# A recommendation tower: products of a unit in one block, and an eleventh embedding table on chip in units 1 to 4

**Profile.** One profiled execution on the slowest core, in us unless ns is written; L12 is line 12 of the kernel. 1 busy time (PEld: TensorE's weight loads), 2 busy tenths in 40 slices (PEclk: granted clock), 3 DMA queues, 4 the chain that ended last, 5 costly groups with the idle time before them and its releaser, 6 DMA issues.

```text
span 363.9 us, 9804 instructions
## 1 busy us (share of the span) xinstructions
PE 330.6 (91%) x4178; PEld 311.3 (86%) x4178; DVE 247.8 (68%) x298; ACT 210.5 (58%) x282; POOL 246.4 (68%) x262
## 2 busy tenths in 40 slices
PE   0886769889999999999999999999999999989976
PEld 0876659789899989999899989999899889978974
DVE  4999717993589546993589547993589537970324
ACT  3699395534857375654856275644856375649222
POOL 5777777777777777777777777777777777770000
PEclk9999999999999999999999999999999999999989
DMA  7999325543256325463265425462256325320310
GB/s 209 369 339 274 98 52 154 149 102 87 67 146 177 109 54 139 109 174 77 68 154 150 129 55 146 100 180 75 70 153 187 90 54 152 92 59 11 92 35 1
DMA packets 32522, 44.93 MB, mean 123 GB/s; under 512 B 18935, under 2 KB 20607, under 8 KB 32478
## 3 DMA queue, kind: packets, MB, share of 16 engines
q1 hardware_dynamic: 23368, 25.95, 25.0%
q0 software_dynamic: 8192, 16.79, 18.0%
q10 hardware_dynamic: 918, 1.56, 1.4%
HBM read 38.07 MB, written 6.20 MB: 122 GB/s over the span
## 4 chain that ended last, share of the span: by engine, by line
PE 39%; DVE 37%; issue 9%; ACT 6%; DMA 5%; ACTq 1%; SPq 1%; DVEq 0%
DVE hot L717 31%; PE ps_gram L472 14%; PE ps_mix L490 5%; PE ps_feat L452 5%; PE ps_feat L453 4%; DMA held_raw<-in_held 4%; PE ps_mix L524 3%; PE ps_feat L438 3%; ACT feat L608 2%; DVE z_l L762 2%; DMA products_dram<-gram 2%; DVE held_l L702 2%; PE ps_mix L529 1%; PE ps_feat L490 1%; DVE h_l L755 1%
## 5 line engine op out<-in xcount | busy, mean ns | idle before, releaser
L412 POOL DMA_INDIRECT emb<-in_tbl,idx x256 | 245.8, 960 | 80.5 <-issue 76.8
L717 DVE TENSOR_TENSOR hot<-ids_row,ps_rows 128x1024 fp32r<-128x1024 int32 x160 | 185.4, 1211 | 15.4 <-PE ps_feat L453 11.1
L452 PE MATMUL ps_feat<-hot,held_h 128*128 128x256 f32 x640 | 163.1, 293 | 16.3 <-DVE held_l L698 10.2
L608 ACT COPY feat<-ps_feat 128x512 f32<-128x512 f32 x104 | 125.5, 1221 | 72.1 <-PE ps_feat L438 37.6
L453 PE MATMUL ps_feat<-hot,held_l 128*128 128x256 f32 x640 | 157.6, 284 | 0.0
L452 PEld LDWEIGHTS ps_feat<-hot,held_h 128*128 128x128 f32 x640 | 123.1, 192 | 19.6 <-issue 15.2
L453 PEld LDWEIGHTS ps_feat<-hot,held_l 128*128 128x128 f32 x640 | 123.4, 193 | 0.0
L472 PEld LDWEIGHTS ps_gram<-feat 128*54 128x54 f32 x2048 | 54.8, 130 | 13.5 <-issue 8.1
L472 PE MATMUL ps_gram<-feat 128*54 128x54 f32 x2048 | 59.9, 215 | 5.1 <-ACT feat L608 3.6
L438 PE MATMUL ps_feat<-ident,emb 128*128 128x128 f32 x256 | 39.9, 279 | 2.4 <-DMA emb<-in_tbl,idx 2.4
L623 ACT COPY gram<-ps_gram 119x432 f32<-119x432 f32 x64 | 34.9, 546 | 9.6 <-PE ps_gram L472 8.3
(11 more groups left out here) (105 smaller groups left out, 258.2 us busy)
## 6 DMA issues: line engine op xcount, KB each, us to landing
ids_row<-in_ids_h SPq DMA_DIRECT2D x40, 256.0 KB, 4.6
products_dram<-gram SPq DMA_DIRECT2D x30, 189.0 KB
emb<-in_tbl,idx POOLq DMA_INDIRECT x256, 3.0
held_raw<-in_held SPq DMA_DIRECT2D x8, 512.0 KB, 10.6
z_raw<-products_dram SPq DMA_DIRECT2D x84, 26.0 KB
held_raw<-in_held ACTq DMA_DIRECT2D x2, 512.0 KB, 4.6
dense<-in_dense_t SPq DMA_DIRECT2D x8, 128.0 KB
w1z_raw<-in_W_top SPq DMA_DIRECT2D x3, 234.0 KB
```

The lines of the kernel that those rows point to most:

```text
L412: pool.indirect_dma_start(emb[:, h, f, :], None, table, bass.IndirectOffsetOnAxis(ap=idx[:, i * UNIT + h, f:f + 1].bitcast(u32), axis=0),) ...
L452: nc.tensor.matmul(dst, held_h[:, o, c, :], hot[:, n % 2, c, :], start=c == 0, stop=False)
L608: nc.scalar.copy(feat_v[:, f, b], src).then_inc(act_out, 1)
L717: nc.vector.tensor_tensor(hot[:, n % 2, chunks, :], bass.AP(ids_row, (n % SLOTS) * UC, [[SLOTS * UC, HR], [0, PC], [1, UC]]), row_nums[:, ...
```

**Timings so far.**

| what | value |
|---|---|
| time, median of 3 runs | 364.57 us (364.22 to 366.21) |
| profiled execution: span | 363.9 us |
| TensorE (PE) busy | 330.6 us, 91% |
| GpSimd (POOL) busy | 246.4 us, 68%; 256 gathers, 245.8 us, and 76.8 us of issue between them |
| VectorE (DVE) busy | 247.8 us, 68%; one-hots 185.4 us |
| ScalarE (ACT) busy | 210.5 us, 58% |
| first and last start of a gather | 4.2 and 326.8 us |
| TensorE transposes of gathered rows | 256, 39.9 us busy, 2.4 us of waiting for gathers |
| longest single wait of TensorE | 10.2 us, for the first tables to be split |

**Reference program.**

```python
e = jnp.stack([tbl_0[ids[:, 0]], ..., tbl_25[ids[:, 25]]], axis=1)       # (2048, 26, 128)
combined = jnp.concatenate([e, r_dense_x[:, None, :]], axis=1)           # (2048, 27, 128)
interact = jnp.einsum('bfd,bgd->bfg', combined, combined)
z = interact[:, TRIU_I, TRIU_J]                                          # (2048, 351)
h = jnp.concatenate([z, r_dense_x], axis=1)                              # (2048, 479)
h = jnp.maximum(h @ W_top1 + b_top1, 0.0)                                # 512 wide
h = jnp.maximum(h @ W_top2 + b_top2, 0.0)                                # 256 wide
y = h @ W_top3                                                           # (2048, 1)
```

**Patch.** The order changes in every unit but the first: all transposes of both tiles now stand among the tables, z and layer 1 stand earlier, layer 2 follows, then all eight batches of products in one block, and layer 3 behind them. A table of 1250 rows (10 chunks) is loaded as an eleventh table. In units 1 to 4 its feature comes from one-hots, and its two gathers and two transposes are left out; in units 0, 5, 6 and 7 it is still gathered. The one-hots lie in a ring of four pieces of four chunks, freed piece by piece, where it was two whole tables. The scratch space of the gathers' descriptors is 4096 bytes of a partition instead of the default.

```diff
+    EXTRA = NH
+    EC = often.shape[1] // D
+    PC = 4
+    PIECES = HC // PC
+    HOTS = 4
+    OFTEN = EXTRA_UNITS
...
+    def tables_of(i):
+        return list(range(NH)) + ([EXTRA] if i in OFTEN else [])
+
+    def pieces_of(o):
+        chunks = EC if o == EXTRA else HC
+        return [(c, min(PC, chunks - c)) for c in range(0, chunks, PC)]
+
+    def bank_count(i, w):
+        first, count = BANKS[w]
+        return count - 1 if i in OFTEN and first + count == NG else count
...
-        for step in merged((rows[:NB], 0.05, 0.8), (tables, 0, 1), ([("dense", 0)], 0.6, 0.8), (z, 0.58, 0.64),
-                           (l1, 0.74, 1)):
+        first_rows, other_rows = (rows[:NB], rows[NB:]) if later else (rows[:NB], [])
+        for step in merged((first_rows, 0.05, 0.5 if later else 0.8), (other_rows, 0.5, 1), (tables, 0, 1),
+                           ([("dense", 0)], 0.6, 0.8), (z, 0.5, 0.56), (l1, 0.6, 0.92)):
             found.append(step)
-            if step[0] == "held" and step[1] + 2 < NH:
-                found += [("hot", (step[1] + 2, q)) for q in range(PIECES)]
-        found += merged((rows[NB:], 0, 1), (gram[:HALF], 0.1, 1), (l2, 0, 0.7), (following[:PIECES], 0, 1))
-        return found + [("parts", 0)] + merged((gram[HALF:], 0, 1), (l3, 0, 0.1), (following[PIECES:], 0, 1))
+            if step[0] == "held" and step[1] + 2 < len(tables):
+                found += hot_steps(step[1] + 2)
+        if later:
+            found += merged((l2, 0, 1), (following[:PIECES], 0, 1))
+            return found + [("parts", 0)] + merged((gram, 0, 1), (following[PIECES:], 0, 1)) + l3
+        found += merged((rows[NB:], 0, 1), (gram[:HALF], 0.1, 1), (following[:PIECES], 0, 1))
+        return found + [("parts", 0)] + merged((gram[HALF:], 0, 1), (following[PIECES:], 0, 1))
...
-        hot = sb("hot", [HR, 2, HC, UC], f32r)
+        hot = sb("hot", [HR, HOTS, PC, UC], f32r)
...
+            often_h = sb("often_h", [HR, EC, D], f32r)
+            often_raw, often_l = raw_and_low("often_l", [HR, EC, D])
...
             def table(i, o):
...
+                for q, (first, count) in enumerate(pieces):
+                    n = hot_nth[i, o, q]
+                    pe.wait_ge(hot_made, n + 1)
+                    for c in range(count):
+                        moving = hot[:, n % HOTS, c, :]
+                        ends = q == len(pieces) - 1 and c == count - 1
+                        nc.tensor.matmul(dst, high[:, first + c, :], moving, start=q == 0 and c == 0, stop=False)
+                        ins = nc.tensor.matmul(dst, low[:, first + c, :], moving, start=False, stop=ends)
+                    ins.then_inc(hot_used, 1)
...
             def one_hot(i, o, q):
...
-                    reached(dve, hot_used, n - 1)
...
+                reached(dve, hot_used, n - HOTS + 1)
...
+                        if OFTEN and i == 1 and k == (NH - 1, 0):
+                            dve.wait_ge(often_high, 1)
+                            nc.vector.tensor_tensor(often_l[:], often_raw[:], often_h[:].bitcast(fp32), ALU.subtract
+                                                    ).then_inc(often_split, 1)
...
+EXTRA_UNITS = (1, 2, 3, 4)
...
-    nc = _bacc.Bacc("TRN2", target_bir_lowering=False, num_devices=1)
+    nc = _bacc.Bacc("TRN2", target_bir_lowering=False, num_devices=1, dynamic_dma_scratch_size=4096)
```

More of the change, by code:

```diff
@@ L28, in pairs, with dlrm_tower_kernel @@
     return out
-def dlrm_tower_kernel(nc, x_t, ids_g, ids_h, gathered, held, w1, b1, w2, b2, w3, out):
+def dlrm_tower_kernel(nc, x_t, ids_g, ids_h, gathered, held, often, w1, b1, w2, b2, w3, out):
     fp32 = mybir.dt.float32
@@ L39, in dlrm_tower_kernel @@
     UC = x_t.shape[1]
-    UNITS, NH = ids_h.shape[0], ids_h.shape[1] // UC
+    UNITS, NH = ids_h.shape[0], ids_h.shape[1] // UC - 1
     D = gathered[0].shape[1]
@@ L67, in dlrm_tower_kernel @@
     HC = held.shape[1] // (NH * D)
-    PIECES = 2
-    PC = HC // PIECES
-    SLOTS = NH
+    EC = often.shape[1] // D
+    PC = 4
+    PIECES = HC // PC
+    SLOTS = NH + 1
     PER_ROW = 2
@@ L75, in dlrm_tower_kernel, with is_last @@
     NB = len(BANKS)
-    NP = -(-NH // 2)
     RING = 3
     GRING = 2
-    assert UNIT == 2 and N1 == 4 and N2 == 2 and NH % 2 == 0
-    assert ZC * ZR == PAIRS and HR == 128 and PC * PIECES == HC and NH % PER_ROW == 0 and GB * M <= BANK
+    HOTS = 4
+    OFTEN = EXTRA_UNITS
+    assert UNIT == 2 and N1 == 4 and N2 == 2 and NH % PER_ROW == 0
+    assert ZC * ZR == PAIRS and HR == 128 and PC * PIECES == HC and GB * M <= BANK
+    assert min(OFTEN, default=2) >= 1
+    def is_last(j):
+        return j == UNITS - 1
     def merged(*spans):
@@ L88, in dlrm_tower_kernel, with hot_steps, steps @@
     HELD_BACK = [("l1", n) for n in range(N1)] + [("l2", n) for n in range(N2)]
-    def steps(later, last=False):
+    def tables_of(i):
[6 more added lines that the diff above has]
+        return count - 1 if i in OFTEN and first + count == NG else count
+    def hot_steps(o):
+        return [("hot", (o, q)) for q in range(len(pieces_of(o)))]
+    def steps(i):
+        later, last = i > 0, is_last(i)
         rows = [("rows", w) for w in range(UNIT * NB)]
-        tables = [("held", o) for o in range(NH)]
+        tables = [("held", o) for o in tables_of(i)]
         gram = [("gram", b) for b in range(BATCHES)]
@@ L130, in dlrm_tower_kernel @@
-    GV = sum(products_by_vector(b) for b in range(BATCHES))
-    GA = BATCHES - GV
+            if step[0] == "held" and step[1] + 2 < len(tables):
[5 more added lines that the diff above has]
+        return found + [("parts", 0)] + merged((gram[HALF:], 0, 1), (following[PIECES:], 0, 1))
@@ new lines, in dlrm_tower_kernel, with closes_bank @@
+    plan = [steps(i) for i in range(UNITS)]
+    def closes_bank(o):
+        return o % 2 == 1 or o == EXTRA
+    ring_nth = {}
+    copy_nth = {}
+    hot_nth = {}
+    for i in range(UNITS):
+        for kind, k in plan[i]:
+            if kind == "rows":
+                ring_nth[i, kind, k] = len(ring_nth)
+                copy_nth[i, kind, k] = len(copy_nth)
+            elif kind == "dense":
+                copy_nth[i, kind, k] = len(copy_nth)
+            elif kind == "held":
+                if k % 2 == 0:
+                    ring_nth[i, kind, k // 2] = len(ring_nth)
+                if closes_bank(k):
+                    copy_nth[i, kind, k // 2] = len(copy_nth)
+                for q in range(len(pieces_of(k))):
+                    hot_nth[i, k, q] = len(hot_nth)
@@ L133, in dlrm_tower_kernel, with pieces_by, last_piece @@
+    ring_bank = {n: bank for bank, n in ring_nth.items()}
+    def pieces_by(i):
+        return sum(len(pieces_of(o)) for u in range(i) for o in tables_of(u))
+    def last_piece(i, o):
+        return hot_nth[i, o, len(pieces_of(o)) - 1]
     ctx = ExitStack()
@@ L164, in dlrm_tower_kernel @@
         ident = sb("ident", [128, 128], fp32)
-        row_ids = sb("row_ids", [HR, HC], i32)
+        row_ids = sb("row_ids", [HR, HC + EC], i32)
         ids_row = sb("ids_row", [128, SLOTS, UC], i32)
-        hot = sb("hot", [HR, 2, HC, UC], f32r)
+        hot = sb("hot", [HR, HOTS, PC, UC], f32r)
         late = {}
@@ L177, in dlrm_tower_kernel @@
             late_at += 4 * math.prod(shape[1:])
-        assert late_at <= placed_at["hot"] + 4 * 2 * HC * UC
+        assert late_at <= placed_at["hot"] + 4 * HOTS * PC * UC
         held_h = sb("held_h", [HR, NH, HC, D], f32r)
         held_raw, held_l = raw_and_low("held_l", [HR, NH, HC, D])
+        if OFTEN:
+            often_h = sb("often_h", [HR, EC, D], f32r)
+            often_raw, often_l = raw_and_low("often_l", [HR, EC, D])
         feat = sb("feat", [128, UC, F], fp32)
@@ L211, in dlrm_tower_kernel @@
         ps_raw = [banks[0:HR, :, :].rearrange("p n d -> p (n d)") for banks in (ps_mix, ps_gram)]
-        row_nums = ps_rows[0:HR, 0, 0:HC].bitcast(i32)
+        row_nums = ps_rows[0:HR, 0, 0:HC + EC].bitcast(i32)
         first_ids_in = sem("first_ids_in")
@@ L216, in dlrm_tower_kernel @@
         rows_in = [[sem(f"rows_in{h}_{w}") for w in range(NB)] for h in range(UNIT)]
-        ids_row_in = [sem(f"ids_row_in{p}") for p in range(NH // PER_ROW)]
+        ids_row_in = [sem(f"ids_row_in{p}") for p in range(NH // PER_ROW + 1)]
         dense_in = sem("dense_in")
@@ L226, in dlrm_tower_kernel @@
         held_split = sem("held_split")
+        often_in = sem("often_in")
+        often_high = sem("often_high")
+        often_split = sem("often_split")
         raw_copied = sem("raw_copied")
@@ L234, in dlrm_tower_kernel @@
         act_out = sem("act_out")
-        dve_out = sem("dve_out")
         gram_done = sem("gram_done")
         gram_act = sem("gram_act")
-        gram_dve = sem("gram_dve")
         gram_stored = sem("gram_stored")
@@ L262, in copied_out @@
         def copied_out(eng, i, *bank):
[L263 to L266, removed]
+            eng.wait_ge(act_out, copy_nth[i, *bank] + 1)
```

(119 more changed lines are left out.)

**Estimate beforehand.** The prediction took TensorE to bound the middle of the run and summed 364.6 + 8.4 + 1 - 3 - 2.2 + 2.5 = 371.3 us. It forecast 371 us, between 363.5 and 377 us.

**Effect.** The edit cost 5.1% of the run time.

The changed kernel takes 384.05 us (median of 4 runs, 382.18 to 384.61); the kernel before took 365.0 us beside it (median of 4). The ratio is 1.0512, with a 95% interval of 1.0454 to 1.0569: slower by about 19 us. The profiled execution has a span of 380.3 us, against 363.9 us before.

What follows compares the result with a forecast made beforehand.

Steps and rivals of the forecast that it cites:

- The direction, slower: Whole kernel: predicted slower than the kernel before, with chance 0.72, against 0.16 for faster and 0.12 for the same.
- GpSimd, ScalarE and VectorE have room: Middle of the run, 205 to 245 us: TensorE is busy for 39.42 of 40 us, the other three are not full.
- may save 0.5 us of small waits in each of six units, 3 us: Six units: undivided products and finer one-hot buffers may cut small waits by 0.5 us each, 3 us in all.
- The table's matmuls, 2.1 us in a unit, 8.4 us in all: Units 1 to 4: 20 added matmuls cost 2.4 us each, less 0.3 us for two transposes; 8.4 us in all.
- The last unit, 2.2 us back: Last unit, 33.4 us before: with its gathers early it loses 2.2 us.
- Stalls on z, 2.5 us: Pair products through DRAM: wanted some 2 us sooner and stored behind the previous unit's output; 2.5 us over the run.
- Unit 1, 1 us for splitting the weights and the new table: Unit 1: VectorE also has the weights and the new table to split, which adds 1 us.
- The strongest way to the other side: If GpSimd's pace holds the units, block order and freed gathers return over 8.4 us: 361 us; chance of faster 0.16.

**Why the prediction was wrong.**

The main cause of the 19 us is that the new order makes pairs of tables open on a feature bank (one of three pieces of PSUM in which TensorE leaves features until ScalarE has copied them) that is still being copied out. With two blocks of transposes between the starts of two pairs and three banks taken in turn, the next pair gets the bank that the pair before it has just closed. TensorE waited 16.6 us for it, in 19 places. With the bank closed longest ago taken instead, and nothing else altered, these waits were 1.1 us and the kernel took 368.2 us against 367.9 us of the kernel before on that chip (ratio 0.9993, 0.9915 to 1.007, against 1.0512 with banks in turn). The direction, slower, was forecast; the forecast of 371.3 us, at most 377 us, was too low by 13 us.

Of the 16.4 us between the two profiles, 11.0 us lie in units 2 to 4 of the eight units of samples (with the table), 3.9 us in units 5 and 6 (without), 3.1 us in unit 0, 0.7 us in unit 1 and 1.3 us in the last unit; 3.6 us came back behind the last products.

- **The step that failed** is the reading that "GpSimd, ScalarE and VectorE have room" and that the order, with finer buffers, "may save 0.5 us of small waits in each of six units, 3 us". ScalarE did have room, 23 us busy of 44; but the sum never followed which bank each pair opens on, and put no wait on the banks. In place of a saving, units with unchanged work went from 40.7 to 42.5 us. The saving itself is there: with the banks right such a unit took 40.6 us on average, 1.4 us of it a wait for z (the pair products, on their way back from DRAM), so without that wait it would take some 39.2 us, 1.5 us less than before (an estimate from these three figures). The Trainium skill, page "Perfetto Trace Analysis", section "Optimization Strategy", says that the same gap repeating on an engine that should be saturated can mean too little SBUF or PSUM for the next tile. The trace agrees on the sign, 19 gaps of up to 1.1 us; but there was enough PSUM here, as the same three banks in another turn removed them.
- **The table's matmuls, 2.1 us in a unit, 8.4 us in all.** The size was right where nothing hid it: TensorE was busy for 41.58 us in a unit with the table and for 39.44 us in one without, 2.14 us more. In the order of before, units with the table took 42.8 us, 2.1 us more than before, though the units behind gave back 0.7 us each. In the new order the table also adds an opening that waits, about 1.1 us in each of the four units. But all of TensorE's busy time grew by only 2.8 us, 330.6 to 333.4: in the undivided block 256 product matmuls take 6.76 us, where in parts they took 7.13 us (four of 0.94 and one of 3.37), and a block of four transposes takes 0.44 us among the tables in the chain of waits, where it had been 0.59 us among the products. That part of the reorder worked, and the sum had only a round figure for it.
- **The last unit, 2.2 us back.** It lost instead: 34.7 us against 33.4 us, with waits for banks of 2.5 us by the trace. With the bank waits removed it took 31.7 us; with them removed and no table, so with no gathers freed, it took 32.0 us. So gathers that end early, the reason given, are hardly needed for it; that the size came near once the banks were right is luck.
- **Behind the last products, no term.** From there to the end the changed kernel took 23.4 us against 27.0 us. The kernel before waited 2.18 us for late parts of z there, and its clock then fell to half; the changed kernel has no such wait and stays at 1.00:

```profile
349.72 0.39 PE L490 MATMUL ps_feat<-late_z_h,w1z_h 117*128 117x256 f32 x1 [2.18 <-DVE late_z_l L762]
...
350.00:352.00 2.00, 2.00 (x12) 2.00 (x12) 1.60 (x4) 0.47 (x2) 0.00 (x0) 0.52 0.00 0
```

- **Stalls on z, 2.5 us.** Measured 2.8 us: the size was right, but the place only in part. The two waits, of 1.4 us each, are in units 5 and 6, which don't have the table; the units with it have none. Without the table they are 7.0 us, and 9.0 us when the bank waits are removed as well, so they are a real second limit of this order, which the table's longer units seem to hide.
- **Unit 1, 1 us for splitting the weights and the new table.** TensorE waited 0.9 us there for split weights, so the size was right. The sum missed unit 0, where ScalarE's copy of the new table, 1.26 us, lengthened a pause of TensorE from 1.50 to 2.66 us; with that copy moved it was 1.50 us again. Unit 1 as a whole, from the last products of unit 0 to its own, took 44.9 us against 44.2 us, where the terms for it add up to some 2.6 us; what came back is not shown.
- **The strongest way to the other side**, an end at 361 us by block order and freed gathers, did not come about even with the banks right: 361 us is a ratio of 0.990, and measured were 0.9993 with the table and 1.0072 without. That pair leans to freed gathers that at least pay for the table there: waits for gathered rows were 2.3 us with it and 6.7 us without, in one execution each. The two intervals overlap, so that is a leaning, not a finding.

Not all of the difference between the two profiled spans is the banks. In the changed one the last 128 product matmuls of unit 0 took 5.85 us at a granted clock of 0.50, where the profiled execution before took 3.43 us at 1.00. A stretch at 0.50 stood there in every experiment's profile too, those without the table and in the order of before among them. Of the executions of the kernel before beside them, 12 of 20 had a mean clock of about 0.991, as the changed kernel had, against 0.995 in its own profiled one. So the kernel before may well have this stretch in some executions too, and whether this part, some 2.4 us between the two profiles, comes from the change is not shown.

**What to carry to other kernels.**

When an order of work changes, list for each buffer who held it last and when that holder was released; an engine at half load can still be the one that is waited for. Buffers taken in turn are right only if they are released in the order in which they were opened; with holders of different lengths, take the one that was released longest ago. And price a change of order and a change of work apart: here the order with well-chosen banks, and the table in the old order, were each within 1% of the kernel before, and most of the loss came from the new order meeting the old turn of the banks.

**What the runs showed of the hardware that was not expected.**

Short pauses of TensorE in unit 0 are followed by a stretch at half the clock. By windows of the changed kernel, and last of the kernel before (the number after the five engines' busy times is the granted clock):

```profile
49.00:50.00 1.00, 0.00 (x0) 0.00 (x0) 0.00 (x0) 1.00 (x3) 0.70 (x2) 1.00 0.18 41
...
51.40:51.60 0.20, 0.14 (x6) 0.01 (x2) 0.00 (x0) 0.20 (x2) 0.20 (x1) 0.84 0.10 21
51.60:51.80 0.20, 0.00 (x0) 0.00 (x0) 0.00 (x0) 0.20 (x1) 0.09 (x1) 0.50 0.01 0
...
52.00:53.00 1.00, 0.00 (x0) 0.00 (x0) 0.00 (x0) 1.00 (x2) 0.93 (x1) 0.50 0.25 66
...
54.00:55.00 1.00, 1.00 (x28) 1.00 (x26) 1.00 (x2) 0.15 (x1) 0.69 (x2) 0.50 0.23 53
...
53.00:54.00 1.00, 1.00 (x49) 1.00 (x43) 0.80 (x2) 0.69 (x2) 0.86 (x1) 1.00 0.32 78
```

TensorE paused for 2.66 us at a granted clock of 1.00 (2.4 GHz), worked for about 1 us from 50.5 us, and paused again for 1.53 us. The clock fell to 0.50 (1.2 GHz) at about 51.5 us, as that work ended. While TensorE is fully busy at 0.50 it starts 28 matmuls in one us, where 49 started in one us of the kernel before at 1.00. The kernel before has pauses of 1.50 and 1.53 us there and kept its clock in the profiled execution; with the copy of the new table moved, the changed kernel had the same two pauses and its clock fell all the same. So the pauses alone don't tell which way it goes. The Trainium skill, page "TensorE: Matmul & The Clock Gate", section "HAM oscillation — how this bites in real kernels", says that waits between groups of matmuls can let the clock fall so that the next group starts cold. The changed kernel's trace agrees, 5.85 us against 3.43 us for the same matmuls; the profiled execution of the kernel before, with its two pauses, does not show it.

Single waits show the same. In the run without the table and with the banks right, waits of 1.74 to 3.10 us were each followed by some microseconds at 0.50, and so was the wait of 2.18 us behind the last products of the kernel before. The 19 waits for banks of the changed kernel, of at most 1.1 us each, and its two waits for z, of 1.4 us each, did not do this: units 2 to 7 run at 1.00.
